# A relational graph layer on one core: GpSimd issues only gathers, and its stores, base transfers and clearings go to other engines

**Trace summary.** How to read it: one execution, slowest core, us unless ns; L and a number is a source line. 1 busy time by engine, 2 the same in 40 slices (tenths; PEclk the granted TensorE clock), 3 DMA queues, 4 the chain that set the end, 5 groups by cost and what they waited for, 6 DMA issues and landing times.

```text
span 2228.7 us, 43990 instructions
## 1 busy us (share of the span) xinstructions
PE 1536.1 (69%) x12063; PEld 1026.8 (46%) x12112; DVE 1296.2 (58%) x4200; ACT 661.2 (30%) x1105; POOL 1627.7 (73%) x1740
## 2 busy tenths in 40 slices
PE   4989999899920057766677666676676667667738
PEld 2434333333300046655555555555555555555628
DVE  6756566766610056666666666666666666666664
ACT  4333333333310023233333323333323333333232
POOL 6767777777777777777777777777777777777751
PEclk8999999999965567898988999989999998898769
DMA  9999999999951111111111111111111111111101
GB/s 339 363 391 395 397 396 395 375 397 397 396 202 47 51 43 39 38 39 37 38 38 37 39 39 38 38 39 39 38 38 39 38 38 38 38 37 38 36 7 58
DMA packets 153186, 307.94 MB, mean 138 GB/s; under 512 B 37675, under 2 KB 71154, under 8 KB 152835
## 3 DMA queue, kind: packets, MB, share of 16 engines
q1 hardware_dynamic: 96849, 238.62, 28.0%
q0 software_dynamic: 55616, 68.82, 11.6%
q10 hardware_dynamic: 704, 0.32, 0.0%
HBM read 81.84 MB, written 225.77 MB: 138 GB/s over the span
## 4 chain that ended last, share of the span: by engine, by line
POOL 48%; issue 23%; DMA 14%; PE 9%; DVE 4%; POOLq 1%; DVEq 1%; ACT 0%; ACTq 0%
POOL gathered_rows L435 26%; POOL h_arena L379 20%; DMA gathered_rows<-message_table,index_slot 13%; PE psum L514 4%; PE psum L552 2%; PE psum L616 2%; POOL x_direct L388 2%; DVE index_slot L858 2%; POOL direct_index L373 1%; DVE y_stage L1064 1%; PE psum L538 0%; DMA x_direct<-h_arena 0%; DMA direct_src<-src_cols 0%; DVE y_stage L870 0%; DVEq L858 0%
## 5 line engine op out<-in xcount | busy, mean ns | idle before, releaser
L435 POOL DMA_INDIRECT gathered_rows<-message_table,index_slot x1043 | 1027.2, 985 | 318.7 <-issue 279.4
L514 PE MATMUL psum<-y_stage,gathered_rows 128*64 128x128 f32 x2086 | 439.3, 313 | 568.3 <-DMA gathered_rows<-message_table,index_slot 537.9
L379 POOL DMA_INDIRECT h_arena<-x_rows,direct_index x520 | 500.1, 962 | 192.9 <-issue 139.0
L514 PEld LDWEIGHTS psum<-y_stage,gathered_rows 128*64 128x64 f32 x2086 | 236.6, 148 | 748.8 <-DMA gathered_rows<-message_table,index_slot 555.2
L870 DVE TENSOR_SCALAR y_stage<-node_iota,dst_key,weight 128x128 f32<-128x128 f32 x1044 | 297.4, 354 | 139.8 <-POOL h_arena L429 139.8
L695 ACT COPY y_stage<-psum 128x512 f32<-128x512 f32 x260 | 267.4, 1029 | 309.7 <-PE psum L552 309.7
L829 DVE COPY y_stage<-psum 128x1024 f32<-128x1024 f32 x196 | 239.7, 1225 | 183.8 <-DMA message_table<-y_stage 128.4
L552 PEld LDWEIGHTS psum<-y_stage,w_pairs 128*64 128x64 f32 x4160 | 331.3, 168 | 0.4 <-ACT y_stage L695 0.3
L552 PE MATMUL psum<-y_stage,w_pairs 128*64 128x64 f32 x4160 | 330.9, 252 | 0.0
L500 PE MATMUL psum<-w_mid,x_hm 128*128 128x512 bf16 x784 | 301.1, 384 | 29.1 <-DVE x_hl L811 24.6
L656 ACT COPY y_stage<-psum 128x1024 f32<-128x1024 f32 x196 | 198.3, 1012 | 394.5 <-DMA message_table<-y_stage 270.2
(11 more groups left out here) (101 smaller groups left out, 955.8 us busy)
## 6 DMA issues: line engine op xcount, KB each, us to landing
message_table<-y_stage SPq DMA_DIRECT2D x392, 512.0 KB, 10.6
gathered_rows<-message_table,index_slot POOLq DMA_INDIRECT x1043, 2.4
x_direct<-h_arena POOLq DMA_DIRECT2D x65, 256.0 KB, 7.1
y_stage<-x_direct SPq DMA_DIRECT2D x260, 64.0 KB
h_arena<-x_rows,direct_index POOLq DMA_INDIRECT x520, 6.5
xT<-x2T SPq DMA_DIRECT2D x1, 6144.0 KB, 29.6
out<-y_stage SPq DMA_DIRECT2D x12, 256.0 KB, 2.0
h_arena<-basis SPq DMA_DIRECT2D x1, 2048.0 KB, 8.2
```

Source lines behind the costliest of these rows:

```text
L379: pool.indirect_dma_start(out=direct_rows[:, s, k, :], out_offset=None, in_=x_rows, in_offset=bass.IndirectOffsetOnAxis(ap=direct_index[:, ...
L435: pool.indirect_dma_start(out=gathered_rows[0:rows, slot, :], out_offset=None, in_=table, in_offset=bass.IndirectOffsetOnAxis(ap=index_slo ...
L514: last = nc.tensor.matmul(psum[0:F, q * BANK:q * BANK + width], gathered_rows[0:rows, slot, :], rhs(k, rows), start=(k == 0), stop=(k == t ...
```

**Old kernel.**

| what | value |
|---|---|
| median of three runs | 2234.38 us |
| the three runs | 2234.38, 2232.74, 2237.02 us |
| span of the profiled execution | 2228.7 us |
| busy: TensorE, VectorE, ScalarE, GpSimd | 1536.1, 1296.2, 661.2, 1627.7 us |
| DMA moved | 307.94 MB |
| chain that ended last | GpSimd 48%, issue 23%, DMA 14%, TensorE 9%, VectorE 4% |

**Computes.**

```python
W = jnp.einsum('rb,bio->rio', comp, basis)
msg = node_feats[src] * norm
seg = etype.astype(jnp.int32) * N + dst
s = jax.ops.segment_sum(msg, seg, num_segments=R * N)
h = jnp.einsum('rni,rio->no', s.reshape(R, N, -1), W) + bias
y = relu(h) + relu(node_feats @ res_w.T + res_b)
y = (y - mean(y, 0)) * rsqrt(var(y, 0) + BN_EPS) * gamma + beta
return layernorm(x + y)
```

**Change tried.** GpSimd's direct gathers are unrolled, in 104 batches of five, in a ring of six. They take their indices straight from the loaded source columns, of which the first ten are loaded ahead. SyncE's queue stores a batch after each tile of the table, two tiles behind. ScalarE issues the base transfers between its evacuations. VectorE clears h, in pieces between its turns and the ring's part at the end. The gathers from the table are unrolled too and use `row_index` directly; they wait for the window's sum instead of for VectorE's index copy.

```diff
-RING = 4
+BATCH = 5
+BATCHES = DIRECT_TILES // BATCH
+RING = 6
...
+            with sp.Fori(0, (NODE_TILES - BEHIND) // RING) as lap:
+                for s in range(RING):
+                    store_tile(RING // 2 * lap + s // 2 + 1, s % 2)
+                    store_direct(RING * lap + s, s, lap)
+            for b in range(NODE_TILES - BEHIND, BATCHES):
+                store_direct(b, b % RING, b // RING)
...
-            def gather_direct(b, s, lap):
-
-                wait(pool, direct_stored[s], 16 * lap)
-                nc.gpsimd.tensor_copy(direct_index[:, s, :],
-                                      direct_src[:, bass.ds(b * DIRECT_PER_TURN, DIRECT_PER_TURN)]
-                                      ).then_inc(direct_copied, 1)
-                pool.wait_ge(direct_copied, b + 1)
+            def gather_direct(b):
+                s = b % RING
+                if b == 0:
+                    pool.wait_ge(s_direct_first, 16)
+                elif b * BATCH == FIRST_COLUMNS:
+                    pool.wait_ge(s_direct_src, 16)
+                if b >= RING:
+                    pool.wait_ge(direct_stored[s], 16 * (b // RING))
                 pool.sem_inc(wait_carrier, 1)
-                for k in range(DIRECT_PER_TURN):
+                for k in range(BATCH):
+                    t = b * BATCH + k
                     pool.indirect_dma_start(
                         out=direct_rows[:, s, k, :], out_offset=None, in_=x_rows,
-                        in_offset=bass.IndirectOffsetOnAxis(ap=direct_index[:, s, k:k + 1], axis=0),
-                    ).then_inc(direct_gathered[s * DIRECT_PER_TURN + k], 16)
...
+                        in_offset=bass.IndirectOffsetOnAxis(ap=direct_src[:, t:t + 1], axis=0),
+                    ).then_inc(direct_gathered[s], 16)
+
+            for b in range(BATCHES):
+                gather_direct(b)
...
+            def gather_table():
+                for n in range(GROUPS - FIRST_GROUP):
+                    if n >= QUADS:
+                        pool.wait_ge(window_summed, n - QUADS + 1)
+                    pool.sem_inc(wait_carrier, 1)
+                    for k in range(GROUP):
+                        tile = (FIRST_GROUP + n) * GROUP + k
+                        slot = n % QUADS * GROUP + k
+                        rows = P if tile < EDGE_TILES - 1 else LAST_TILE_ROWS
+                        if tile < EDGE_TILES:
+                            pool.indirect_dma_start(
+                                out=gathered_rows[0:rows, slot, :], out_offset=None, in_=table,
+                                in_offset=bass.IndirectOffsetOnAxis(ap=row_index[0:rows, tile:tile + 1], axis=0),
+                            ).then_inc(gathered[slot], 16)
...
+            dve.wait_ge(w_copied, 4)
+            for z in range(RING_AT // ZERO_COLUMNS):
+                nc.vector.memset(hT[:, z * ZERO_COLUMNS:(z + 1) * ZERO_COLUMNS], 0.0).then_inc(h_zeroed, 1)
+                with dve.Fori(ZERO_TURN + z, ZERO_TURN + z + 1) as i:
+                    table_turn(i)
...
+            for s in range(RING):
+                dve.wait_ge(direct_stored[s], 16 * len(range(s, BATCHES, RING)))
+            nc.vector.memset(hT[:, RING_AT:ROWS_AT], 0.0).then_inc(h_zeroed, 1)
             table_stored(dve)
...
-                for q in range(QUADS):
-                    indices(FIRST_GROUP + q, q)
...
                         dve.wait_ge(window_summed, n + 1)
-                        indices(g + QUADS, q)
```

More of the change, by code:

```diff
@@ L63 @@
 FIRST_GROUP = DIRECT_TILES // GROUP
-RING = 4
+BATCH = 5
+BATCHES = DIRECT_TILES // BATCH
+RING = 6
 RING_AT = 2 * ROW
-ROWS_AT = RING_AT + RING * DIRECT_PER_TURN * F
+ROWS_AT = RING_AT + RING * BATCH * F
 BEHIND = 2
-FOUND_LAP = 3
-FLAG_LAP = 8
+FIRST_COLUMNS = 2 * BATCH
+BASES_TURN = 4
+LOAD_TURN = 5
 KEY_TURN = 12
+ZERO_TURN = KEY_TURN + 2
+ZERO_COLUMNS = 2048
 RES_CHUNKS = TURNS - 1
 RES_NODES = NODES_PADDED // RES_CHUNKS
-assert DIRECT_TILES % GROUP == 0 and TURNS % RING == 1 and RES_NODES * RES_CHUNKS == NODES_PADDED
+assert DIRECT_TILES % (GROUP * BATCH) == 0 and (NODE_TILES - BEHIND) % RING == 0 and BATCHES >= NODE_TILES and RES_NODES * RES_CHUNKS == NODES_PADDED
 assert 0 <= GROUPS - FIRST_GROUP - TURNS * QUADS < QUADS
@@ L117, in gnn_program @@
         direct_span_dram = nc.dram_tensor("direct_span", [DIRECT_TILES], i32).ap()
-        x_direct = nc.dram_tensor("x_direct", [TURNS, P, DIRECT_PER_TURN * F], f32).ap()
+        x_direct = nc.dram_tensor("x_direct", [P, DIRECT_TILES * F], f32).ap()
         xT = sb("xT", [P, NODES_PADDED], f32)
@@ L134, in gnn_program @@
         direct_rows = h_arena[:, RING_AT:ROWS_AT].rearrange(
-            "p (s k f) -> p s k f", s=RING, k=DIRECT_PER_TURN)
+            "p (s k f) -> p s k f", s=RING, k=BATCH)
         dst_rows = h_arena[0:GP, ROWS_AT:ROWS_AT + GJ * GE].bitcast(i32)
@@ L186, in gnn_program @@
         span_d = sb("span_d", [TURNS, DIRECT_PER_TURN], i32)
-        direct_index = sb("direct_index", [P, RING, DIRECT_PER_TURN], i32)
         comp_sb = sb("comp_sb", [P, P], f32)
@@ L216, in gnn_program @@
         s_edges = sem("s_edges")
+        s_direct_first = sem("s_direct_first")
         s_direct_src = sem("s_direct_src")
-        direct_copied = sem("direct_copied")
-        direct_gathered = [sem(f"direct_gathered_{s}") for s in range(RING * DIRECT_PER_TURN)]
+        direct_gathered = [sem(f"direct_gathered_{s}") for s in range(RING)]
         direct_stored = [sem(f"direct_stored_{s}") for s in range(RING)]
@@ L318, in _, with store_tile, store_direct @@
             sp.dma_start(weight[:, :], weight_cols).then_inc(s_weight, 16)
[L320 to L326, removed]
+            def store_tile(i, t):
+                for u in range(UNITS):
+                    sp.wait_ge(act_free if u % 2 == 0 else dve_free, 4 * i + 2 * t + u // 2 + 3)
+                    sp.dma_start(table_tiles[2 * i + t, :, u * UNIT:(u + 1) * UNIT],
+                                 stage(t, u)).then_inc(stored[t * UNITS + u], 16)
+            def store_direct(b, s, lap):
+                sp.wait_ge(direct_gathered[s], 16 * BATCH * (lap + 1))
+                sp.dma_start(x_direct[:, bass.ds(b * BATCH * F, BATCH * F)],
+                             direct_rows[:, s, :, :].rearrange("p k f -> p (k f)")).then_inc(direct_stored[s], 16)
+            for t in range(BEHIND):
+                store_tile(0, t)
+            with sp.Fori(0, (NODE_TILES - BEHIND) // RING) as lap:
[4 more added lines that the diff above has]
+                store_direct(b, b % RING, b // RING)
             table_stored(sp)
             for s in range(RING):
-                sp.wait_ge(direct_stored[s], 16 * len(range(s, TURNS, RING)))
+                sp.wait_ge(direct_stored[s], 16 * len(range(s, BATCHES, RING)))
             group_span, direct_span = modes(sp)
@@ L336, in load_direct @@
                         wait(sp, pair_scaled, QUADS * (i - 1) + q + 1)
-                        sp.dma_start(direct_x[:, q, :], x_direct[i, :, q * PAIR * F:(q + 1) * PAIR * F]
+                        sp.dma_start(direct_x[:, q, :],
+                                     x_direct[:, bass.ds((i * DIRECT_PER_TURN + q * PAIR) * F, PAIR * F)]
                                      ).then_inc(direct_loaded[q], 16)
@@ L366, in _ @@
                                     base=-F, pattern=[[-1, F]], channel_multiplier=1).then_inc(constants, 1)
-            pool.wait_ge(s_direct_src, 16)
-            def gather_direct(b, s, lap):
-                wait(pool, direct_stored[s], 16 * lap)
-                nc.gpsimd.tensor_copy(direct_index[:, s, :],
-                                      direct_src[:, bass.ds(b * DIRECT_PER_TURN, DIRECT_PER_TURN)]
-                                      ).then_inc(direct_copied, 1)
-                pool.wait_ge(direct_copied, b + 1)
+            def gather_direct(b):
[6 more added lines that the diff above has]
+                    pool.wait_ge(direct_stored[s], 16 * (b // RING))
@@ L427, in _ @@
-            for s in range(RING):
-                pool.wait_ge(direct_stored[s], 16 * len(range(s, TURNS, RING)))
-            nc.gpsimd.memset(hT[:, RING_AT:ROWS_AT], 0.0).then_inc(h_zeroed, 1)
+                        in_offset=bass.IndirectOffsetOnAxis(ap=direct_src[:, t:t + 1], axis=0),
+                    ).then_inc(direct_gathered[s], 16)
+            for b in range(BATCHES):
+                gather_direct(b)
             for s in range(2 * UNITS):
@@ L453, in gather_groups @@
                             gather(n % QUADS * GROUP + k, P if tile < EDGE_TILES - 1 else LAST_TILE_ROWS)
+            def gather_table():
[12 more added lines that the diff above has]
+                            ).then_inc(gathered[slot], 16)
             group_span, direct_span = modes(pool)
             with pool.If((group_span < WINDOW) & (direct_span < NARROW)):
-                gather_groups(FIRST_GROUP, TURNS)
+                gather_table()
             with pool.Else():
@@ L622, in _ @@
         def _(act):
```

(47 more changed lines are left out.)

**Effect.** New time over old: 0.9564, so faster.

The kernel takes 2138.11 us (median of four runs, 2132.36 to 2139.76) against 2234.26 us before on the same chip: a ratio of 0.9564, 95% interval 0.9549 to 0.9579. The profiled execution took 2139.76 us, span 2137.9 us.

What follows compares the result with a forecast made beforehand. GpSimd was taken to bound the kernel, before the edge loop and inside it. The terms summed as 2234 - 114 + 20 - 8, about 2132 us; the forecast was 2130 us, 2102 to 2160.

Steps and rivals of the forecast that it cites:

- the main cause: Before the edge loop: stores, index copies, longer gaps, base transfers and clearings leave GpSimd's path, 114 us in all.
- the step that failed: In the edge loop: with VectorE's index copies gone, some gathers of over 1 us may shorten, about 8 us in all.
- The pitch of the gathers: GpSimd's x-row gathers before the loop: about 0.95 us plus a 0.30 us gap, 1.25 us, left unchanged.
- The way to a slower kernel: Unrolled code of 1563 gathers raises the pitch by 0.15 us each, ending near 2360 us; chance of slower 0.03.
- The price of the ring: Before the loop: GpSimd stands still some 20 us, as batch 0 is stored only behind the table's third tile.

**Why the prediction was right, and where it was off.**

The prediction said 2130 us (2102 to 2160); 2138.11 us came. Its account of the main cause held: **before the edge loop GpSimd's own instruction stream sets when the loop can start, and the change took about 100 us of other work out of that stream.** The first gather from the table moved from 784.6 to 684.8 us, and the time fell by 96.2 us.

**The start of the loop carries over to the end one for one.** Three runs put one piece of the removed work back on GpSimd. Start and span are of the same profiled execution, the time is the median of the runs:

| kernel | first gather from the table, us | span, us | span less first gather, us | time, us |
|---|---|---|---|---|
| before | 784.6 | 2228.7 | 1444.1 | 2234.26 |
| after | 684.8 | 2137.9 | 1453.1 | 2138.11 |
| after, index copies back on GpSimd | 753.0 | 2205.0 | 1452.0 | 2206.76 |
| after, stores of x rows back on GpSimd | 736.6 | 2188.1 | 1451.5 | 2188.03 |
| after, base transfers and clearings back on GpSimd | 703.7 | 2158.9 | 1455.2 | 2157.84 |

In the four kernels with the new loop the start varies by 68.2 us and the rest by 3.7 us. In the kernel before, with the old loop, the rest is 7.4 to 11.1 us shorter; the step that failed, below, is about this. The copies alone are worth 68.7 us of the time, the stores 49.9, the base transfers and clearings 19.7. They add to more than the gain, since copies and stores that are put back are paid in 104 batches where the kernel before paid in 65 turns.

**A faster queue for the stores was not the gain.** The gain might have come from SyncE's queue moving the stores of x rows faster, so that the table's end sooner. With these stores back on GpSimd's queue the last store of the table was issued at 637.8 us, against 638.3 us in the kernel after. Only GpSimd's time to issue them came back, 60.7 us for 104, less the waits for the ring that vanished.

**The pitch of the gathers stayed.** The prediction left the gap of 0.30 us between gathers alone because static index columns had it before. It is 0.30 us in the unrolled code too, within batches and between them. The way to a slower kernel that the prediction named, unrolled code that raises the pitch by 0.15 us, did not come about.

**The price of the ring was found ahead, and a little high.** The prediction put a halt of about 20 us on GpSimd where the first store of the ring comes behind the third tile of the table. That wait was 14.9 us; with two shorter ones behind it the ring cost some 17 us. From there on GpSimd ran at its own pace, as the prediction said, but with nothing to spare: each of the other 25 waits is 0.30 us, no longer than the fixed gap, but it is the store of the slot that the profile names as its end. A further cut of GpSimd's work ahead of the loop may therefore not carry over one for one; none was tried. All in all the prediction had the table's gathers start near 690 us; they start at 684.8 us.

**The step that failed is the 8 us that the loop should give back.** The prediction said that some gathers of over 1 us would shorten once VectorE copies no indices. In the profile after, the stretch of the 1043 gathers takes 12.1 us more, not 8 less: 996 instead of 985 ns for the mean gather. The index copies were not what made gathers long: in the kernel before none of the 1043 begins while VectorE copies indices. Long gathers are those that begin while VectorE does certain other work, which the change left alone. In the kernel after a gather takes 0.945 us in the mean when VectorE is idle at its start (442 of them), 1.124 us when VectorE builds the 128x512 selection matrix of a direct tile (131), and 1.017 us when it multiplies or subtracts two operands in SBUF (227). For the subtractions a run shows that they lengthen gathers: with one operand of two of them read from PSUM instead of SBUF, on half the partitions, the mean gather fell to 976 ns and the kernel to 2117.76 us. For the selection matrices no run does.

The new form of the loop shifted when gathers and this work meet. 131 gathers begin during a 128x512 selection in the kernel after, 69 in the same kernel with the old loop; in the kernel before it was 78, and with the new loop alone 127. That goes with a mean gather of 996 and 992 ns with the new loop, 987 and 985 ns with the old. Why the new form falls so stays open. As a whole the new loop neither gains nor loses: alone in the kernel before it took 2234.7 us against 2234.56 us, a ratio of 1.0006 (0.9995 to 1.0017). There its stretch of gathers was 7.3 us longer and what follows the last gather 4.1 us shorter, in one execution of each. In the kernel after GpSimd starts the loop 6.5 us sooner than with the old form, since it needs no index copy first.

That the forecast still came within some 8 us of the time owes something to luck. In the two profiles the loop was some 20 us worse than forecast, its start 5 us and what follows it 3 us better, which leaves a gain of 90.8 us; the medians differ by 96.2 us, 5 us more.

**What to carry to other kernels.**

Where one engine's instruction stream sets the start of the next stage, price every instruction on it that is not its own work, gaps included: a copy of 0.2 us cost 0.7 us because the next gather had to wait for it, and a DMA issue 0.6 us. Look first for an engine that waits at that point anyhow, and put the work there; where stores of a ring move to an in-order queue with other transfers, ask what the first store stands behind, and what waits behind a store that isn't ready. A saving on an engine that only feeds the bottleneck is counted only if a row shows the bottleneck waiting for it. And taking work off one engine shifts when its other work meets the bottleneck: here more gathers met a long VectorE instruction afterwards, not fewer.

**What the runs showed of the hardware.**

A gather on GpSimd waits for a running VectorE subtraction with both operands in SBUF. The timeline of the kernel after, VectorE and GpSimd, while VectorE splits the weights (start us, us, what):

```profile
26.52 1.23 DVE L799 TENSOR_TENSOR h_arena<-h_arena,w_high 128x1024 f32<-128x1024 f32 x1 [2.18 <-ACT w_lowhigh L634]
26.95 1.65 POOL L397 DMA_INDIRECT h_arena<-x_rows,direct_src  x1 [0.30 <-issue]
27.78 0.69 DVE L800 CAST w_mid<-h_arena 128x1024 bf16<-128x1024 f32 x1
28.50 1.22 DVE L801 TENSOR_TENSOR w_lowhigh<-h_arena,w_mid 64x1024 bf16<-64x1024 f32 x1
28.89 1.65 POOL L397 DMA_INDIRECT h_arena<-x_rows,direct_src  x1 [0.30 <-issue]
...
33.04 1.22 DVE L801 TENSOR_TENSOR w_lowhigh<-h_arena,w_mid 64x1024 bf16<-64x1024 f32 x1
33.43 1.65 POOL L397 DMA_INDIRECT h_arena<-x_rows,direct_src  x1 [0.30 <-issue]
```

Each gather that begins inside a subtraction ends 0.82 to 0.85 us after the subtraction does: 28.60 against 27.75, 30.54 against 29.72, 35.08 against 34.26 us. These take 1.65 us where a free one takes 0.94 us, so they lose 0.71 us. The Trainium skill, page "SBUF — State Buffer", section "Who interferes with whom", states that a VectorE instruction with two SBUF inputs contends with a GpSimd instruction that reads SBUF. The trace agrees: a gather takes its indices from a column in SBUF, and it was held until the subtraction had ended.

Not every long VectorE instruction does this. In the same trace 188 gathers of x rows begin during VectorE's 1.22 us copy of a product from PSUM (L835), and they take 0.944 us in the mean, 0.953 us at most. In the edge loop 131 gathers begin during a 128x512 selection (L918), which reads one array and one column of numbers from SBUF, and take 1.124 us in the mean.

The second surprise is SyncE's queue: with batches of x rows gathered more slowly, the table's last store moved from 638.3 to 696.3 us, though neither the table's own work nor its bytes had changed. The queue's stores of x rows wait for their gathers, and the table's stores wait behind them. It cost nothing only because the x rows ended later still: the first gather from the table came at 753.0 us.
